# Linear-attention stage of a fused two-layer kernel: norms for two batches at once, routing closer to its batch, output bias on TensorE

**Profiler page.** One profiled execution on the slowest core, in us unless ns is written; L12 is line 12 of the kernel. 1 busy time (PEld: TensorE's weight loads), 2 busy tenths in 40 slices (PEclk: granted clock), 3 DMA queues, 4 the chain that ended last, 5 costly groups with the idle time before them and its releaser, 6 DMA issues. The chain is left out here.

```text
span 1597.9 us, 33826 instructions
## 1 busy us (share of the span) xinstructions
PE 1315.1 (82%) x8964; PEld 1068.9 (67%) x8995; DVE 756.8 (47%) x2640; ACT 646.3 (40%) x1973; POOL 625.3 (39%) x836
## 2 busy tenths in 40 slices
PE   6888888842999999999999949877761299999967
PEld 2444444432999999999999926655551188888755
DVE  5557777650333333333333346755442055555558
ACT  5777777721222222222222214444453133333345
POOL 3335666661111111111111101155667455555568
PEclk9999999955999999999999979989975599999989
DMA  4222333226777777777777463344223445455478
GB/s 121 73 74 86 101 103 95 89 86 185 246 226 237 221 224 234 224 220 239 223 221 238 137 214 114 94 124 127 83 77 119 126 151 156 154 159 153 135 271 281
DMA packets 203958, 257.27 MB, mean 161 GB/s; under 512 B 108560, under 2 KB 172176, under 8 KB 194128
## 3 DMA queue, kind: packets, MB, share of 16 engines
q1 hardware_dynamic: 182608, 200.06, 41.6%
q0 software_dynamic: 19488, 53.34, 9.2%
q10 hardware_dynamic: 1680, 1.71, 0.5%
HBM read 197.50 MB, written 63.56 MB: 163 GB/s over the span
## 5 line engine op out<-in xcount | busy, mean ns | idle before, releaser
L789 POOL DMA_INDIRECT y_dram<-e_y,e_index x71 | 69.4, 977 | 452.0 <-DVE e_y L834 438.7
L876 PE MATMUL e_y_ps<-down_sb,e_hidden 128*128 x852 | 195.5, 379 | 0.0
L811 ACT ACTIVATE e_gate<-e_gate_ps,e_w_gu 128x128 f32<-128x128 f32 x284 | 81.2, 368 | 265.5 <-PE e_gate_ps L867 258.3
L1370 POOL DMA_INDIRECT y_dram<-e_y,e_index x143 | 138.3, 967 | 122.6 <-DVE e_index L1399 113.4
L867 PE MATMUL e_gate_ps<-e_rows_t,e_w_gu 128*128 128x128 f32 x1136 | 139.9, 277 | 39.3 <-DVE e_rows_t L839 39.3
L827 DVE SCALAR_TENSOR_TENSOR e_hidden<-e_up_ps,e_w_gu,e_gate 128x128 f32<-128x128 f32 x284 | 79.9, 344 | 192.2 <-PE e_up_ps L867 192.2
L876 PEld LDWEIGHTS e_y_ps<-down_sb,e_hidden 128*128 128x128 f32 x852 | 156.4, 190 | 18.4
L867 PEld LDWEIGHTS e_gate_ps<-e_rows_t,e_w_gu 128*128 128x128 f32 x1136 | 139.3, 194 | 42.9 <-issue 39.4
L1016 POOL DMA_INDIRECT rows_dram<-l_copies,l_slot_i x128 | 126.9, 991 | 82.3 <-issue 45.4
L1444 PE MATMUL e_gu_ps<-gate_up_sb,e_rows_t 128*128 x572 | 155.6, 395 | 1.0 <-issue 0.4
L332 ACT ACTIVATE probs_sb<-s_ps,row_neg_sb 128x128 f32<-128x128 f32 x512 | 149.8, 408 | 3.3 <-DVE row_neg_sb L409 3.2
(11 more groups left out here) (197 smaller groups left out, 2397.8 us busy)
## 6 DMA issues: line engine op xcount, KB each, us to landing
e_w_gu<-gate_up SPq DMA_DIRECT2D x71, 1393.5 KB, 6.3
e_rows<-rows_dram SPq DMA_DIRECT2D x143, 128.5 KB, 2.1
c_y_in<-y_dram SPq DMA_DIRECT2D x32, 512.0 KB, 5.2
e_rows<-rows_dram SPq DMA_DIRECT2D x560, 16.0 KB
l_y_in<-y_dram SPq DMA_DIRECT2D x32, 256.0 KB
down_sb<-down SPq DMA_DIRECT2D x32, 192.0 KB
x_in_sb<-x SPq DMA_DIRECT2D x32, 128.0 KB
ctx_t_sb<-ctx_t SPq DMA_DIRECT2D x32, 128.0 KB, 2.2
```

What stands on the lines that cost most here:

```text
L789: pool.indirect_dma_start(out=D.y0, out_offset=at_rows(index[:, t % RB, :]), in_=y[:, t % YB, :], in_offset=None).then_inc(y_out[t % YB], 16)
L811: last = act.activation(gate[:, t % 2, c, :], gate_ps[:, c, :], ACT.Silu, bias=bias(t, c, slice(0, P)))
L876: last = pe.matmul(y_ps[t % 2][:, :], hidden[:, t % 2, c, :], W.down[:, bass.ds(e, 1), c, :].squeeze(1), start=(c == 0), stop=(c == NCH - 1))
L1370: pool.indirect_dma_start(out=D.y1, out_offset=at_rows(index[:, t % IB, :]), in_=y[:, t % YB, :], in_offset=None).then_inc(y_out[t % YB], 16)
```

**Old kernel.**

| | us |
|---|---|
| median of 3 runs (range) | 1591.48 (1591.03 to 1602.88) |
| profiled execution, own time | 1599.91 |
| profiled execution, span | 1597.9 |
| TensorE busy | 1315.1 (82%) |
| VectorE (DVE) busy | 756.8 (47%) |
| ScalarE (ACT) busy | 646.3 (40%) |
| GpSimd (POOL) busy | 625.3 (39%) |

**Reference program.**

```python
x = x + _L0_ffn_ref(_layernorm(x), ...)          # its expert rows are summed here: x2
# linear attention, 16 heads of 16
q, k, v = split(n @ Wq + bq), split(ctx @ Wk + bk), split(ctx @ Wv + bv)   # n = layernorm(x2)
out = (q @ k.T / sqrt(16)) @ v                   # no softmax, so q @ (k.T @ v)
x = x + (out @ Wo + bo)                          # x3
# routing of the next mixture, xf = layernorm(x3)
probs = softmax(xf @ gate_w.T)                   # 16 experts
top_w, top_idx = top_k(probs, 4)
top_w = top_w / sum(top_w)
...
```

**Modification.** The variances, roots and scale arithmetic of both norms are done for groups of NB = 2 batches (before: 4), in rings of NR = 4 groups. The distances between tasks become shorter: the projection of batch b is in round b + 6 instead of b + 8, the row copies in b + 14 instead of b + 20, the scatter in b + 16 instead of b + 21, `choose(m)` in 4m + 15 instead of 4m + 19, `place(m)` in 4m + 16 instead of 4m + 20 and first in DVE's round instead of last. On ScalarE the copy of o comes ahead of the row copies. The output bias is no longer added by GpSimd: a product of ones with bias/128 opens the accumulation of the projection, and DVE adds x2 itself. Rings: x2 10 to 8, xs 10 to 9, copies 3 to 4.

```diff
-    YIN, XTWO, KVS, XS, XC, KVR = 3, 10, 3, 10, 3, 2
+    NB, NR = 2, 4
+    YIN, XTWO, KVS, XS, XC, KVR = 3, 8, 3, 9, 4, 2
 ...
-    LAST = B + 22
+    LAST = B + 17
 ...
-            if 2 <= t - 1 < B:
-                load_ctx(t - 1)
+            if 2 <= t + 1 < B:
+                load_ctx(t + 1)
 ...
     @block.gpsimd
-        def add_bias(b):
-            pool.wait_ge(x2_ready, b + 1)
-            wait(pool, x3_ready, b - 1)
-            pool.tensor_tensor(x2_biased[:, b % 2, :], x2[:, b % XTWO, :], bias_o[:, :], ALU.add).then_inc(biased, 1)
+        pool.tensor_scalar(K.bias_share[:, :], bias_o[:, :], 1.0 / P, None, ALU.mult).then_inc(biased, 1)
         for t in range(LAST):
-            if 0 <= t - 7 < B:
-                add_bias(t - 7)
-            if 0 <= t - 20 < B:
-                stamp(t - 20)
-            if 0 <= t - 21 < B:
-                scatter(t - 21)
+            if 0 <= t - 14 < B:
+                stamp(t - 14)
+            if 0 <= t - 16 < B:
+                scatter(t - 16)
 ...
     @block.scalar
         for t in range(LAST):
-            if 0 <= t - 6 < B:
-                copy_xn_t(t - 6)
+            if t >= 2 and t % NB == 0 and t // NB - 1 < B // NB:
+                root(ln3, t // NB - 1, var3_ready, rooted3)
+            if 0 <= t - 4 < B:
+                copy_xn_t(t - 4)
+            if 0 <= t - 3 < B:
+                normalise_in(t - 3)
+            if t >= 8 and t % NB == 0 and t // NB - 4 < B // NB:
+                root(ln4, t // NB - 4, var4_ready, rooted4)
+            if 0 <= t - 4 < B:
+                copy_q(t - 4)
+            if 0 <= t - 10 < B:
+                copy_xs_t(t - 10)
+            if 0 <= t - 9 < B:
+                normalise_out(t - 9)
             if 0 <= t - 5 < B:
-                normalise_in(t - 5)
-            if 0 <= t - 13 < B:
-                normalise_out(t - 13)
-            if 0 <= t - 6 < B:
-                copy_q(t - 6)
+                copy_o(t - 5)
             if 0 <= t - 14 < B:
-                copy_xs_t(t - 14)
-            if 0 <= t - 20 < B:
-                copy_rows(t - 20)
-            if 0 <= t - 7 < B:
-                copy_o(t - 7)
-            if (t - 4) % MB == 0 and 0 <= (t - 4) // MB < MACROS:
-                root(ln3, (t - 4) // MB, var3_ready, rooted3)
-            if (t - 12) % MB == 0 and 0 <= (t - 12) // MB < MACROS:
-                root(ln4, (t - 12) // MB, var4_ready, rooted4)
-            if (t - 19) % MB == 0 and 0 <= (t - 19) // MB < MACROS:
+                copy_rows(t - 14)
+            if (t - 15) % MB == 0 and 0 <= (t - 15) // MB < MACROS:
 ...
     @block.vector
         def add_attention(b):
             dve.wait_ge(out_done, b + 1)
-            dve.wait_ge(biased, b + 1)
-            dve.tensor_tensor(x3[:, b, :], out_ps[:, :], x2_biased[:, b % 2, :], ALU.add).then_inc(x3_ready, 1)
+            dve.tensor_tensor(x3[:, b, :], out_ps[:, :], x2[:, b % XTWO, :], ALU.add).then_inc(x3_ready, 1)
 ...
         for t in range(LAST):
-            if 0 <= t - 8 < B:
-                add_attention(t - 8)
+            if (t - 16) % MB == 0 and 0 <= (t - 16) // MB < MACROS:
+                place((t - 16) // MB)
+            if t >= 2 and t % NB == 0 and t // NB - 1 < B // NB:
+                sharpen(ln3, t // NB - 1, rooted3, xn_ready, norm3_ready)
+            if 0 <= t - 6 < B:
+                add_attention(t - 6)
+            if t >= 7 and (t - 7) % NB == 0 and (t - 7) // NB < B // NB:
+                variance(ln4, (t - 7) // NB, stat4_done, var4_ready)
+            if 0 <= t - 2 < B:
+                add_kv_bias(t - 2)
+            if t >= 8 and t % NB == 0 and t // NB - 4 < B // NB:
+                sharpen(ln4, t // NB - 4, rooted4, xs_ready, norm4_ready)
             if 0 <= t < B:
                 mix(t)
-            if (t - 11) % MB == 0 and 0 <= (t - 11) // MB < MACROS:
-                variance(ln4, (t - 11) // MB, stat4_done, var4_ready)
-            if (t - 3) % MB == 0 and 0 <= (t - 3) // MB < MACROS:
-                variance(ln3, (t - 3) // MB, stat3_done, var3_ready)
-            if 0 <= t - 4 < B:
-                add_kv_bias(t - 4)
-            if (t - 12) % MB == 0 and 0 <= (t - 12) // MB < MACROS:
-                sharpen(ln4, (t - 12) // MB, rooted4, xs_ready, norm4_ready)
-            if (t - 4) % MB == 0 and 0 <= (t - 4) // MB < MACROS:
-                sharpen(ln3, (t - 4) // MB, rooted3, xn_ready, norm3_ready)
-            if 0 <= t - 5 < B:
-                mask_sum(t - 5)
-            if (t - 19) % MB == 0 and 0 <= (t - 19) // MB < MACROS:
-                choose((t - 19) // MB)
-            if (t - 20) % MB == 0 and 0 <= (t - 20) // MB < MACROS:
-                place((t - 20) // MB)
+            if t % NB == 1 and t // NB < B // NB:
+                variance(ln3, t // NB, stat3_done, var3_ready)
+            if 0 <= t - 3 < B:
+                mask_sum(t - 3)
+            if (t - 15) % MB == 0 and 0 <= (t - 15) // MB < MACROS:
+                choose((t - 15) // MB)
 ...
     @block.tensor
         def project(b):
+            wait(pe, x3_ready, b)
+            pe.matmul(out_ps[:, :], K.ones[:, :], K.bias_share[:, :], start=True, stop=False)
             pe.wait_ge(o_copied, b + 1)
-            wait(pe, x3_ready, b)
             for k in range(CH):
-                last = pe.matmul(out_ps[:, :], o_t[:, b % 2, k, :], wo[:, k, :], start=(k == 0), stop=(k == CH - 1))
+                last = pe.matmul(out_ps[:, :], o_t[:, b % 2, k, :], wo[:, k, :], start=False, stop=(k == CH - 1))
 ...
-            if 0 <= t - 8 < B:
-                project(t - 8)
             if 0 <= t - 6 < B:
-                turn_in(t - 6)
+                project(t - 6)
             if 0 <= t - 4 < B:
-                kv_product(t - 4)
-            if 0 <= t - 6 < B:
-                query(t - 6)
+                turn_in(t - 4)
+            if 0 <= t - 2 < B:
+                kv_product(t - 2)
+            if 0 <= t - 4 < B:
+                query(t - 4)
+            if 0 <= t - 3 < B:
+                sum_products(t - 3)
+            if 0 <= t - 10 < B:
+                turn_out(t - 10)
             if 0 <= t - 5 < B:
-                sum_products(t - 5)
-            if 0 <= t - 14 < B:
-                turn_out(t - 14)
-            if 0 <= t - 7 < B:
-                attend(t - 7)
-            if 0 <= t - 15 < B:
-                gate_logits(t - 15)
-            if (t - 19) % MB == 0 and 0 <= (t - 19) // MB < MACROS:
-                prefix((t - 19) // MB)
+                attend(t - 5)
+            if 0 <= t - 11 < B:
+                gate_logits(t - 11)
+            if (t - 15) % MB == 0 and 0 <= (t - 15) // MB < MACROS:
+                prefix((t - 15) // MB)
```

More of the change, by code:

```diff
@@ L919, in linear_attention_and_routing @@
     y_in, ctx_t = sb("y_in", [P, YIN, TOP0, DIM]), sb("ctx_t", [P, YIN, CH, P])
-    x2, x2_biased = sb("x2", [P, XTWO, DIM]), sb("x2_biased", [P, 2, DIM])
+    x2 = sb("x2", [P, XTWO, DIM])
     xn, xn_t, q_t = sb("xn", [P, 2, DIM]), sb("xn_t", [P, CH, P]), sb("q_t", [P, 2, CH, P])
@@ L925, in linear_attention_and_routing @@
     for ln, tag in ((ln3, "ln3"), (ln4, "ln4")):
-        ln.stat, ln.mv = sb(tag + "_stat", [P, 2, 6]), sb(tag + "_mv", [P, 2, MB, 2])
-        ln.v, ln.log, ln.r, ln.sq, ln.scale, ln.shift = (sb(f"{tag}_{n}", [P, 2, MB]) for n in ("v", "log", "r", "sq", "scale", "shift"))
+        ln.stat, ln.mv = sb(tag + "_stat", [P, 2, 6]), sb(tag + "_mv", [P, NR, NB, 2])
+        ln.v, ln.log, ln.r, ln.sq, ln.scale, ln.shift = (sb(f"{tag}_{n}", [P, NR, NB]) for n in ("v", "log", "r", "sq", "scale", "shift"))
     logits, top_val, top_idx = sb("logits", [P, MB, E1]), sb("top_val", [P, MB, 8]), sb("top_idx", [P, MB, 8], U32)
@@ L1038, in root @@
             act.wait_ge(ready, m + 1)
-            act.activation(ln.log[:, m % 2, :], ln.v[:, m % 2, :], ACT.Ln).then_inc(logged, 1)
+            act.activation(ln.log[:, m % NR, :], ln.v[:, m % NR, :], ACT.Ln).then_inc(logged, 1)
             act.wait_ge(logged, logs)
-            act.activation(ln.r[:, m % 2, :], ln.log[:, m % 2, :], ACT.Exp, scale=-0.5).then_inc(done, 1)
+            act.activation(ln.r[:, m % NR, :], ln.log[:, m % NR, :], ACT.Exp, scale=-0.5).then_inc(done, 1)
         def normalise_in(b):
-            m, j = b // MB, b % MB
+            m, j = b // NB, b % NB
             act.wait_ge(norm3_ready, m + 1)
             wait(act, xn_t_done, b - 1)
-            act.activation(xn[:, b % 2, :], x2[:, b % XTWO, :], ACT.Identity, bias=ln3.shift[:, m % 2, j:j + 1],
-                           scale=ln3.scale[:, m % 2, j:j + 1]).then_inc(xn_ready, 1)
+            act.activation(xn[:, b % 2, :], x2[:, b % XTWO, :], ACT.Identity, bias=ln3.shift[:, m % NR, j:j + 1],
+                           scale=ln3.scale[:, m % NR, j:j + 1]).then_inc(xn_ready, 1)
         def copy_xn_t(b):
@@ L1071, in normalise_out @@
             wait(act, copied, b - XS + 1)
-            act.activation(xs[:, b % XS, :], x3[:, b, :], ACT.Identity, bias=ln4.shift[:, m % 2, j:j + 1],
```

(49 more changed lines are left out.)

**Estimate beforehand.** The prediction took GpSimd's list of 128 scatters to end the linear-attention stage: first projection 955, first scatter 1016, last projection 1157, then 56 us of batches to 1213 instead of 1261.5, 48 us less, so 1543 us, range 1527 to 1564.

**After the run.** Run time went down by 2.8%.

| | before | after |
|---|---|---|
| median of 4 runs, us (range) | 1595.83 (1591.03 to 1602.88) | 1551.39 (1550.94 to 1553.06) |
| ratio after / before | | 0.9718, 95% interval 0.9686 to 0.9750 |
| profiled execution, own time, us | 1599.91 | 1553.06 |
| its span, us | 1597.9 | 1551.3 |

The account below looks back on a forecast made before the run.

Parts of the forecast that it names:

- first projection at 955: Start of the linear-attention stage: first projection at about 955 us instead of 960.4, two rounds fewer to fill.
- first scatter at 1016: GpSimd's first scatter: ten rounds of 6.1 us after the first projection, at 1016 us instead of 1039.5.
- last projection at 1157: TensorE's last projection: 21 rounds of 6.7 us after the first scatter, at 1157 us; before it was at 1186.1.
- scatters done at 1213: End of GpSimd's scatters in the stage: at 1213 us instead of 1261.5, 48 us less.
- ten to eleven batches: GpSimd's work left after the last projection: ten to eleven batches of 5.3 us, 56 us.
- 6.7 us a round: Length of rounds from first scatter to last projection: from about 26.5 us a group of four, with some DVE delay.
- The 32.5: Length in us of a group of four rounds in the kernel before, from 18 rounds in 146.6 us, 8.1 each.
- 3.5 us a group for the copy of o: Saving on the projection's 1.16 us wait for ScalarE's copy of o, held up by the four row copies.
- 4.8 us a group for the gate product's wait for `place`: Saving on TensorE's gate product, which waits 4.81 us for the running counts in the round of place.
- 2.3 us a group for the bias product: Added cost of the bias product on TensorE: two passes, 0.57 us a round.
- relieving GpSimd of the bias is the main gain: Follow-up rival on GpSimd's bias additions: putting them back costs about 20 us over 22 batches, 1566 to 1575 us.
- the denser DVE program would hold rounds at 8.9 us: Rival: with DVE and ScalarE's root handovers, last projection at 1231, whole 1615 us; chance of slower 0.04.

Follow-up runs that it names:

- the two orders alone: The kernel before with only place(m) moved first in DVE's round and ScalarE's copy of o ahead of the row copies: 1566.71 us, ratio 0.9811.

**Why the prediction was right, and where steps of it missed.**

Forecast was 1543 us with a range of 1527 to 1564, from 1591.5; measured were 1551.4 us, a ratio of 0.9718 (0.9686 to 0.9750) to the kernel before.

**The main cause of the measured outcome.** The stage ends with GpSimd's list of 128 scatters, four for each of the 32 batches. GpSimd is faster than the rounds: it scatters four batches in 21 us, and in each group of four rounds (34.2 us before, 28.9 on average after) it waits for the slots that `place` computes. So its list ends when the last such wait ends, plus some 5.3 us for each batch left. Shorter rounds bring that wait forward, and routing closer to its batch leaves fewer batches behind it. The scatter behind the last wait of over 2 us, before and after:

```profile
1175.30 1.06 POOL L1016 DMA_INDIRECT rows_dram<-l_copies,l_slot_i  x1 [5.55 <-DVE weights_sb L1207]
```

```profile
1155.21 1.04 POOL L1014 DMA_INDIRECT rows_dram<-l_copies,l_slot_i  x1 [2.90 <-DVE weights_sb L1202]
```

| kernel | that wait ends at, us | batches from there | last scatter starts at, us |
|---|---|---|---|
| before | 1175.3 | 16 | 1260.5 |
| after | 1155.2 | 12 | 1217.0 |
| after, copy of o behind the four row copies | 1174.1 | 12 | 1235.8 |
| after, routing four rounds later | 1143.3 | 16 | 1226.3 |
| after, `place` at the end of DVE's round (this wait is for the row copies) | 1145.0 | 16 | 1228.0 |
| after, with all three of these | 1171.3 | 16 | 1254.7 |
| before, with the two orders alone (nine additions in between) | 1086.3 | 24 | 1221.2 |

These are times of one profiled execution each. From before to after, 20 us come from the earlier wait and 23 from the drain behind it. Three edits carry the gain. With the copy of o put back behind the row copies the kernel takes 1.0% more of the time of before (16 us), with `place` put back to the end of DVE's round 0.8% more (13 us), with the routing put back by four rounds 0.7% more (10.5 us), each to within 6 us. With all three put back the ratio to the kernel before is 0.9964, so together they carry 39 of the 45 us. The two orders alone, set into the kernel before, give a ratio of 0.9811, 30 us.

**The terms of the sum.** The forecast chained four: first projection at 955, first scatter at 1016, last projection at 1157, scatters done at 1213. The trace has 953.6, 1015.6, 1156.6 and 1218. The step that missed among these is the last one: after the last projection ten to eleven batches were to be left, 56 us; the scatters end 61 us behind it, which at 5.3 us a batch is 11.6 batches. The forecast counted them by rounds, but the rounds at the end are shorter than GpSimd's 5.3 us a batch: the round in which batches 20 to 23 get their slots is 2.5 us long, and when the last projection starts, GpSimd is 1.4 us into the first of the 12 batches released there.

**A step that missed under a number that held.** The forecast built a group of four rounds as 32.5 - 4.8 - 3.5 + 2.3, about 26.5 us, and took 6.7 us a round with some DVE delay. The mean over the 21 rounds from the first scatter's is 6.75 us. But the four steady groups in it take 28.3, 29.5, 28.4 and 29.5 us, 7.2 us a round, and the last five rounds, in which TensorE has fewer products, 5.2 us each. The 32.5 is such a mean too: the steady groups of before take 34.2 us. That the mean came out this near is in part luck, since the parts missed both ways:

- The 3.5 us a group for the copy of o was right: with the copy put back, a group takes 32.5 us on average against 28.9.
- The 4.8 us a group for the gate product's wait for `place` was twice what this edit is worth in the kernel after: with `place` last again the wait is 2.0 us and the group 2.3 us longer. The rest of the 4.8 us went with something else in the change; DVE's shorter wait for the roots (at most 1.5 us there, 2.76 before) points to the roots, which were moved forward in ScalarE's round, but they were not moved alone.
- The 2.3 us a group for the bias product was too much: nothing of it shows. With the bias added by GpSimd again the kernel takes 1555.8 us, a ratio of 0.9735 (0.9705 to 0.9765) beside 0.9718, and a group 29.1 us. The product stands ahead of the projection's wait for the copy of o and runs inside it.
- Not in the sum at all: the round of `choose`. Four plain rounds of 5.86 us would be 23.4 us; the other 5.5 us of a group are this stop and what follows it. TensorE stands still for 1.1 us ahead of the group's last gate product and for 1.9 us until DVE has chosen, and the products behind it run at half the clock. The windows of the kernel after around one such stop (length; busy us and instructions of PE, PEld, DVE, ACT, POOL; granted clock; DMA share; GB/s):

```profile
1094.90:1099.10 4.20, 1.24 (x10) 0.98 (x8) 3.87 (x22) 3.08 (x11) 0.37 (x1) 0.87 0.62 174
1099.10:1104.90 5.80, 5.79 (x16) 3.72 (x17) 3.48 (x16) 1.17 (x4) 2.58 (x3) 0.51 0.12 43
1104.90:1110.80 5.90, 5.90 (x36) 4.45 (x35) 4.51 (x15) 3.86 (x11) 4.55 (x6) 1.00 0.46 141
```

The projection takes 1.91 us behind the stop against 1.13, the key and value product 3.07 against 1.88. The Trainium skill says in "TensorE: Matmul & The Clock Gate", Part 1: The HAM clock gate, that the throttled state is the default and activity releases it; the trace agrees, 0.51 behind the stop and 1.00 one round later. The slow stretch is not new, it has moved: in the kernel before it stands behind the 4.81 us wait for `place`, with the projection at 2.05 us:

```profile
1106.30:1112.00 5.70, 5.69 (x14) 3.68 (x15) 3.76 (x13) 1.36 (x3) 3.16 (x4) 0.50 0.14 49
```

So the change took away the stop of 4.81 us, but a steady group still has one stretch at half clock.

**The rivals.** That relieving GpSimd of the bias is the main gain fell: with the additions there the last scatter starts at 1216.8, without at 1217.0. This holds for the rounds of the kernel after, in which GpSimd has time to spare. With the two orders alone, the distances of before and 5.5 to 6.0 us in the plain rounds, GpSimd itself sets the pace from 1086 us on; what its additions cost there was not tried. That the denser DVE program would hold rounds at 8.9 us did not come about: plain rounds are 5.86 us, TensorE busy throughout, where they were 6.6.

**What stays open.** The norm groups of two were not run alone, nor was the new place of the roots. Together with the two rounds' earlier projection and the bias on TensorE they are worth 0.2 to 0.6% in the kernel with the three edits put back. That something among them costs too is suggested, not shown: with the two orders alone, and groups of four, a group of rounds took 26.0 us in its profiled execution against 28.9, though without the bias product and with fewer stops followed by half clock.

**What to carry to other kernels.**

Where every engine works through a fixed list each round, look at each wait of the engine that fills the round and ask what stands ahead of its releaser in that engine's list: two tasks moved within their rounds gave two thirds of this gain, with no work removed. Where one engine's serial list ends the stage, look for its last wait and count the work left behind it; an earlier start is worth nothing by itself if the engine waits again later, as GpSimd does here for 6.4 to 8.4 us a group. Work put ahead of a wait on the same engine is free up to the length of that wait, so price an added operation by the idle time at its place and not by its duration. And where a forecast uses a mean over rounds, check the steady rounds and the last ones apart.

**What the runs showed of the hardware.**

- A stop of about 3 us on TensorE costs more than itself. In the kernel after, the 1.09 and 1.88 us of waiting at `choose` are followed by 5.8 us at a granted clock of 0.51. With a somewhat shorter stop (0.21 and 1.94 us, the two orders alone) the outcome differed between groups of one execution, though the two waits were the same in each; the windows behind two such stops in that kernel:

```profile
1050.10:1053.00 2.90, 2.90 (x13) 1.90 (x12) 2.50 (x10) 1.28 (x3) 2.24 (x4) 0.66 0.29 106
...
1104.10:1107.00 2.90, 2.90 (x16) 1.79 (x14) 2.50 (x10) 1.36 (x3) 2.24 (x4) 1.00 0.26 91
```

  The first of these rounds took 7.2 us and the second 5.5. That kernel's executions also spread over 11 us (1557.9 to 1569.2), those of the kernel after over 2 us; that the one explains the other was not tried.

- One indirect scatter of 128 rows holds GpSimd 0.97 us and the next starts 0.30 us later, the same in every kernel here (medians 971 to 974 ns) and hardly dependent on what the other engines do. The Trainium skill says in "DMA: Bandwidth & Descriptors", SWDGE vs HWDGE vs iDMA, that software running on GpSimd computes the descriptors of the DMAs issued from it. That GpSimd is busy at all during an issue fits that; the trace shows only the time, and no run here varied the number of rows.
